# First attention in 64-row tiles, with its turns of keys and queries in another order

## What was changed

Queries are rotated before they are transposed, as the keys are: VectorE makes the products with cosine and sine, GpSimd adds them, TensorE transposes two heads at once and ScalarE copies them with the scale. A head then has 64 rows, in queries and keys, and one product of 320 columns with the mask replaces five smaller ones of 128 rows. The ring of three key slots becomes two. The transposes of keys and queries ("turns") go one to each of the eight steps, and the side work of VectorE, GpSimd and ScalarE has another order. The epsilon of the local layer norm is added on VectorE.

```diff
-    wqs = sb("wqs", [P, H0, P])
+    wq = sb("wq", [P, H0 * DH])
-    csT = sb("csT", [P, N])
-    qT = sb("qT", [P, 2, H0, P])
-    KT = sb("KT", [P, H0, RING * P])
-    KG = sb("KG", [P, H0, NSEG])
+    qT = sb("qT", [P, 2, PAIRS, P])
+    KT = sb("KT", [P, PAIRS, KROW])
...
+        def q(n, np_, half):
+            if half == 0:
+                pe.wait_ge(rot_products, 2 * n + 1)
+            else:
+                pe.wait_ge(e0_done, n + 1)
+            pe.matmul(ps_r[:, :], xT[:, np_, :], wq[:, half * 512:half * 512 + 512],
+                      start=True, stop=True).then_inc(q_ready, 1)
...
+        def side_turn(t, p):
+
+            pe.wait_ge(turn_copied, 8 * t + p + TURNS)
+            if p in (0, 2, 3):
+                keys_turn(t, max(p, 1))
+            elif p in (1, 4):
+                query_turn(t, {1: 2, 4: 3}[p])
+            elif p == 7:
+                keys_turn(t + 1, 0)
+            else:
+                query_turn(t + 1, p - 5)
...
             for a in range(2):
-                h = 2 * p + a
                 pe.matmul(bank[:, a, 0:KEYS], identb[:, :], masks[:, bass.ds(w, 1), a, :].rearrange("p a k -> p (a k)"),
                           start=True, stop=False)
-                for k, slot in enumerate(slots):
-                    at = LOCAL[a] + k * P
-                    pe.matmul(bank[:, a, at:at + P], qT[:, par, h, :], KT[:, h, bass.ds(slot * P, P)],
-                              start=False, stop=False)
...
+                rows = slice(DH * a, DH * a + DH)
+                at = (KLOC, 0)[a]
+                if a == 0 and p % 2 == 0:
+                    pe.wait_ge(turn_copied, 8 * t + {0: 3, 2: 4, 4: 6, 6: 8}[p])
+                if a == 0 and p == 0:
+                    pe.wait_ge(kg_copied, t + 1)
+                mm = pe.matmul(bank[:, a, 0:KEYS], qT[rows, par, p, :], KT[rows, p, at:at + KEYS],
+                               start=False, stop=True)
             mm.then_inc(scores_ready, 1)
...
@@ TensorE, the steps of a tile
                 for p in range(PAIRS):
-                    if p == 5:
-                        logit_turn(n)
-                    scores(t, par, p, slots, t % WIN)
-                    if p:
-                        seg_scores(t, par, p)
-                    if p == 1:
+                    scores(t, par, p, t % WIN)
+                    if p == 0:
+                        kv(n, np_, 0, i + par)
+                    elif p == 1:
                         kv(n, np_, 1)
...
+                    if p == 4:
+                        logit_turn(n)
+                    elif p == 5:
+                        pk_turn(n)
                     elif p == 6:
                         seg_sums(n)
...
+                        turn(t, p - 1, (t, p))
+                    if p == 0:
+                        q(n, np_, 0)
+                    elif p == 4:
+                        q(n, np_, 1)
+                    elif p == 2 and not is_first(t):
+                        out_proj(t - 1, np_)
+                    elif p == 7:
+                        seg_turn(n)
...
@@ GpSimd, the steps of a tile
+                    norm(t, p)
+                    if p == 0:
                         add_halves(n, 0)
+                    elif p == 1:
+                        add_halves(n, 1)
+                        weigh(n)
+                    elif p == 2:
+                        add_query(n, 0)
                     elif p == 3:
+                        deviation(n)
+                    elif p == 4:
                         keep_values(t, par, 1)
...
                     elif p == 5:
                         gain(n, 0)
...
+                        add_query(n, 1)
+                    elif p == 6:
+                        seg_deviation(n)
                         gain(n, 1)
...
+                    elif p == 7:
                         keep_values(n, 1 - par, 0)
...
@@ VectorE, the steps of a tile
+                    maxima(t, p)
+                    if p == 0:
+                        rotate(n, w, 0)
+                    elif p == 1:
+                        rotate(n, w, 1)
+                    elif p == 2:
+                        mark = own.done(stats(n, 1))
+                    elif p == 4:
+                        seg_shift(n, own)
                     elif p == 5:
+                        seg_weights(n)
+                    elif p == 6:
+                        add_bias(n, 0)
                     elif p == 7:
...
+                        seg_keys(n, own)
                     recips(t, p)
...
+                    if p == 0:
+                        rotate_query(n, w, 0)
+                    elif p == 1:
                         stats(n, 0)
                     elif p == 2:
...
+                        variance(n, own, mark)
                     elif p == 3:
...
+                        if not is_first(t):
+                            residual(t - 1)
+                        logits(n)
                     elif p == 4:
...
+                        rotate_query(n, w, 1)
+                        seg_probs(n, own)
                     elif p == 5:
...
+                        normalise(n, 0, own)
+                        normalise(n, 1, own)
                     elif p == 6:
+                        seg_variance(n, own)
+                    elif p == 7:
+                        copy_segments(n, n % WIN)
                         add_bias(n, 1)
```

More of the change, by code:

```diff
@@ L32 @@
 LOCAL = (0, NSEG)
-RING = 3
+KROW = 2 * P + 2 * NSEG
+KLOC = NSEG
+KSEG = (NSEG + 2 * P, 0)
+TURNS = 3
 E, F = 8, 512
@@ L154, in layer0_attention @@
     q_ready = sem("q_ready")
[L155 removed]
+    q_products = sem("q_products")
+    qr_done = sem("qr_done")
     wl_done = sem("wl_done")
@@ L277, in kv, with logit_turn @@
             else:
-                pe.wait_ge(rot_products, 2 * n + 1)
+                pe.wait_ge(q_products, 2 * n + 1)
             pe.matmul(ps_r[:, :], xT[:, np_, :], wkv[:, half * 512:half * 512 + 512],
                       start=True, stop=True).then_inc(kv_ready, 1)
-        def q(n, np_, quad):
-            if quad == 0:
+        def q(n, np_, half):
[5 more added lines that the diff above has]
+                      start=True, stop=True).then_inc(q_ready, 1)
+        def logit_turn(n):
+            pe.wait_ge(logit_done, n + 1)
+            if is_first(n) or (isinstance(n, int) and n == 1):
                 pe.wait_ge(rot_products, 2 * n + 2)
             else:
[L287 to L295, removed]
                 pe.wait_ge(res_done, n - 1)
-            else:
-                pe.wait_ge(q_done, 4 * n + 4)
-            pe.transpose(ps_r[0:H0, 0:P], logit[:, :], ident[:, :]).then_inc(logit_turned, 1)
+            pe.transpose(ps_g[0:H0, 0:P], logit[:, :], ident[:, :]).then_inc(logit_turned, 1)
         def pk_turn(n):
             pe.wait_ge(pk_done, n + 1)
-            pe.matmul(ps_r[:, 0:H0], pk[:, :], ident[0:H0, 0:H0], start=True, stop=True).then_inc(pk_turned, 1)
+            pe.wait_ge(q_products, 2 * n + 2)
+            pe.matmul(ps_g[:, 0:H0], pk[:, :], ident[0:H0, 0:H0], start=True, stop=True).then_inc(pk_turned, 1)
         def seg_sums(n):
@@ L313, in keys_turn @@
         def keys_turn(n, j):
[L315 to L318, removed]
+            pe.wait_ge(vst_done, 2 * n + j // 2 + 1)
             for k in range(2):
@@ L322, in keys_turn, with query_turn @@
                                   ident[:, :])
-            mm.then_inc(keys_ready, 1)
+            mm.then_inc(turn_ready, 1)
+        def query_turn(n, j):
+            pe.wait_ge(qr_done, 2 * n + j // 2 + 1)
+            for k in range(2):
+                h = 4 * j + 2 * k
+                mm = pe.transpose(ps_k[:, k * P:(k + 1) * P], qr[:, h:h + 2, :].rearrange("p h d -> p (h d)"),
+                                  ident[:, :])
+            mm.then_inc(turn_ready, 1)
+        def side_turn(t, p):
[8 more added lines that the diff above has]
+                query_turn(t + 1, p - 5)
         def seg_turn(n):
             pe.wait_ge(gk_done, n + 1)
-            pe.transpose(ps_r[:, 0:P], gk[:, :, :].rearrange("p a d -> p (a d)"), ident[:, :]).then_inc(gk_turned, 1)
+            pe.transpose(ps_g, gk[:, :, :].rearrange("p a d -> p (a d)"), ident[:, :]).then_inc(gk_turned, 1)
         def out_proj(t, par):
-            if not (isinstance(t, int) and t == TILES - 1):
-                pe.wait_ge(q_done, 4 * t + 12)
+            if isinstance(t, int) and t == TILES - 1:
+                pe.wait_ge(kg_copied, TILES + 1)
+            else:
+                pe.wait_ge(rot_products, 2 * t + 6)
             pe.wait_ge(o_copied, 4 * t + 4)
@@ L335, in out_proj, with scores @@
             mm.then_inc(proj_ready, 1)
[L337 to L340, removed]
+        def scores(t, par, p, w):
             if p >= 2 or not is_first(t):
@@ L345, in scores, with turn @@
             for a in range(2):
-                h = 2 * p + a
                 pe.matmul(bank[:, a, 0:KEYS], identb[:, :], masks[:, bass.ds(w, 1), a, :].rearrange("p a k -> p (a k)"),
```

(127 more changed lines are left out.)

101 lines of the change are left out of this document (26 added, 75 removed).

## The program it belongs to

```python
q = heads(x @ Wq)
kv = heads(x @ Wkv)
q = _apply_rotary(q, emb) * SCALE            # t*cos + rotate_half(t)*sin
kv = _apply_rotary(kv, emb)
lq = q.reshape(bh, windows, W, DH)
lkv = _look_around(kv.reshape(bh, windows, W, DH), -1.0)      # window before, own window
lkv = _layernorm(lkv, ln_local_g, ln_local_b)
lsim = jnp.einsum('bwid,bwjd->bwij', lq, lkv)
gkv = kv.reshape(bh, nseg, S, DH)                             # S = 16
pkv = jax.nn.softmax(gkv @ Wproj, axis=-2)
gkv = _layernorm(jnp.einsum('bnsd,bnsr->bnrd', gkv, pkv), ln_global_g, ln_global_b)
gsim = jnp.einsum('bnd,brd->bnr', q, gkv)
...
attn = jax.nn.softmax(concat([gsim, lsim]) with masks, axis=-1)
out = attn @ concat([gkv, lkv])
return heads_back(out) @ Wout + bout
```

## The kernel as it stood

| what | value |
|---|---|
| median of 3 runs | 2537.79 us |
| the profiled execution | 2534.41 us, span 2532.6 us |
| TensorE busy, whole span | 2162.4 us (85%) |
| VectorE, ScalarE, GpSimd busy | 1745.0, 1274.4, 1049.8 us |
| from 700 to 1000 us, inside the first attention | TensorE busy 279.33, VectorE 198.31, ScalarE 165.58, GpSimd 194.43 us; granted clock 0.99 |
| VectorE maxima of a pair, from 300 to 1000 us | 817 ns each |
| ScalarE exponentials of one head, and reading its sum | 523 and 196 ns |
| GpSimd multiplication for one head | 630 ns |
| ScalarE copy of transposed probabilities | 703 ns |

### Its profile

The page is one execution under the profiler, slowest core; times in us unless marked ns, Lnnn a source line. Parts: engine busy times, 40 slices in busy tenths (PEclk is TensorE's granted clock), DMA queues, the critical chain, the costliest instruction groups (busy, mean ns, idle before and its releaser), DMA issues. The chain is left out here.

```text
span 2532.6 us, 49965 instructions
## 1 busy us (share of the span) xinstructions
PE 2162.4 (85%) x15162; PEld 1450.3 (57%) x15162; DVE 1745.0 (69%) x4280; ACT 1274.4 (50%) x2668; POOL 1049.8 (41%) x1574
## 2 busy tenths in 40 slices
PE   3999999999999999999956489999999999976575
PEld 2787877877877777878733243333333333335343
DVE  3666666666766666666647589999989999724454
ACT  1555555555555565555521016676666667730232
POOL 3766756666666666666633300000000000014565
PEclk9999999999999999999967659999999999975799
DMA  3011110110110110110111331121121120021111
GB/s 120 24 46 36 31 45 27 41 45 23 44 45 23 44 45 22 45 45 22 45 48 66 84 50 18 20 34 19 24 29 19 24 29 2 2 116 46 55 49 34
DMA packets 102920, 100.43 MB, mean 40 GB/s; under 512 B 48309, under 2 KB 89144, under 8 KB 102176
## 3 DMA queue, kind: packets, MB, share of 16 engines
q1 hardware_dynamic: 98160, 87.60, 13.9%
q0 software_dynamic: 4656, 11.49, 1.5%
HBM read 48.53 MB, written 50.46 MB: 39 GB/s over the span
## 5 line engine op out<-in xcount | busy, mean ns | idle before, releaser
L1489 DVE TENSOR_REDUCE cmax<-ps_q 128x1 f32<-128x512 f32 x1024 | 640.3, 682 | 71.2 <-PE ps_q L1377 70.8
L1341 ACT ACTIVATE pT<-ps_t 128x1024 f32<-128x1024 f32 x512 | 495.9, 1023 | 291.1 <-PE ps_t L1394 291.0
L476 ACT ACTIVATE pr<-ps_s,nmax 128x320 f32<-128x320 f32 x512 | 265.5, 523 | 415.5 <-DVE nmax L765 414.1
L1377 PE MATMUL ps_q<-ka,qa 62*128 62x512 f32 x1024 | 396.9, 494 | 53.9 <-DMA ka<-parts_dram 27.1
L1377 PEld LDWEIGHTS ps_q<-ka,qa 62*128 62x128 f32 x1024 | 165.2, 191 | 390.7 <-DVE cmax L1489 328.8
L594 POOL TENSOR_SCALAR pr<-pr,prec 128x320 f32<-128x320 f32 x512 | 316.1, 629 | 0.0
L1314 POOL COPY vg<-v 128x36 f32<-128x36 f32 (+1 forms) x128 | 20.8, 221 | 695.4 <-PE ps_o L1405 695.1
L351 PE MATMUL ps_s<-KT,qT 128*128 (+1 forms) x2048 | 307.9, 277 | 0.0
L351 PEld LDWEIGHTS ps_s<-KT,qT 128*128 128x128 f32 x2048 | 283.1, 192 | 19.4 <-issue 13.0
L554 POOL TENSOR_TENSOR spare<-spare 128x1 f32<-128x1 f32 x321 | 104.9, 327 | 417.2 <-DVE prec L770 414.8
L1405 PE MATMUL ps_o<-pT,vg 128*32 128x512 f32 x2048 | 274.1, 607 | 0.5 <-ACT pT L1341 0.3
(11 more groups left out here) (246 smaller groups left out, 3418.3 us busy)
## 6 DMA issues: line engine op xcount, KB each, us to landing
rows_dram<-blank SPq DMA_DIRECT2D x32, 1032.0 KB, 5.7
gV<-gk_dram SPq DMA_DIRECT2D x66, 128.0 KB, 2.9
parts_dram<-part SPq DMA_DIRECT2D x16, 512.0 KB, 3.1
qa<-parts_dram SPq DMA_DIRECT2D x128, 64.0 KB
ka<-parts_dram SPq DMA_DIRECT2D x128, 64.0 KB
w<-in_w SPq DMA_DIRECT2D x2, 2048.0 KB, 10.5
xT<-in_xT SPq DMA_DIRECT2D x34, 64.0 KB, 4.8
b<-in_b SPq DMA_DIRECT2D x1, 2048.0 KB, 17.2
```

Of the source, the lines that this page charges most:

```text
L476: e = act.activation(pr[:, p % 2, a * KEYS:(a + 1) * KEYS], ps_s[p % 2][:, a, 0:KEYS], ACT.Exp, bias=nmax[:, p % 2, a:a + 1], scale=1.0, a ...
L1341: act.activation(pT[:, step % 2, 2 * k:2 * k + 2, :], ps_t[k][:, :, :], ACT.Exp, scale=SCALE1).then_inc(t_exp, 1)
L1377: pe.matmul(ps_q[bank(s, (kind, c))][:, :], qa[r, hg, a // 2, k * P:(k + 1) * P], ka[r, hg, a // 2, h * 512:(h + 1) * 512], start=True, st ...
L1489: dve.tensor_reduce(cmax[:, a, k, h:h + 1], ps_q[bank(s, (kind, c))][:, :], AX.X, ALU.max, negate=True).then_inc(unit_read, 1)
```

## Timing with the edit

The edit hardly moved the run time (+0.43%).

The changed kernel takes 2549.49 us, the median of 6 runs (2543.09 to 2550.2); the kernel before takes 2537.28 us in the runs beside it. The ratio is 1.0043, with a 95% interval of 1.003 to 1.0056. The profiled execution took 2549.56 us, its span is 2547.8 us.

What follows compares the result with a forecast made beforehand. TensorE was to lead the first attention, with VectorE's side work also on the path. Each tile loses 2.1 us, 1.5 returning as waits: 32 times 0.6 is 19, plus 7 at the start; 2538 less 26 is 2512 us, range 2468 to 2545.

Steps and rivals of the forecast that it cites:

- TensorE gets less to do: First attention: 2.1 us a tile come off TensorE, 1.2 from scores at about 1.4 us a pair, 0.9 from queries.
- VectorE keeps its work: First attention: VectorE's work stays, with rotating queries at 3.0 us replacing four products of 0.69 us.
- The late steps: In each first-attention tile, VectorE's path takes 5.6 us for the fifth step, 5.2 for the sixth, over TensorE's roughly 4.1.
- The wait at the tile's end: TensorE's 1.4 us wait for segment keys becomes about 2 us or more, for segment keys and key copies.
- The start: At the kernel's start, 1 MB less is loaded, an estimated gain of 7 us.
- The way to the other side: Fifth and sixth steps cost VectorE and GpSimd 1 us a tile more than counted: about 2545 us; slower given 0.16.

## Looking back

### Why the prediction was wrong

The prediction said 2512 us, faster, by a gain of 26 us, with a range of 2468 to 2545. The kernel took 2549.5 us, slower by 12. The main cause is two costs that no term of the sum had. VectorE, which is on the path together with TensorE, was stretched by GpSimd operations that the new order put beside its own; and TensorE, with less to do and a wait of 2.32 us in place of 1.43 at the end of a tile, had its granted clock halved for 5.6 us of every tile on average.

With two GpSimd operations moved away from VectorE's (the second query sum one step earlier, the second multiplication by the gain held back until the segment keys are done), and nothing else changed, the kernel took 2461.8 us, 88 us less. With TensorE's wait filled by nine useless products, and nothing else changed, it took 2501.4 us, 48 us less. With both moves and five such products it took 2433.5 us. So the change holds a gain of 4% (ratio 0.9601), and these two costs ate more than all of it.

- **TensorE gets less to do.** Right in kind, too small in size. The forecast was 2.1 us a tile: 1.2 from scores, at 1.4 us a pair, and 0.9 from queries. Scores took 1.10 us a pair, not 1.4, which alone is 3.6 us a tile in place of 1.2. I had added up two products of 64 rows one behind the other at 0.57 us each. The masks stand ahead of both, the second product starts 0.01 us behind the first, and the two together took 0.74 us (611.64 to 612.38 in the changed kernel), so they overlap. The Trainium skill, "TensorEngine Tiling (Array Packing)", section "Theoretical Speedup", gives up to two times for a dimension of 64 or less; here it is 1.5 for these two products (1.14 to 0.74). The queries took what I had given them, about 2.9 us: two projections of 0.86 and 0.97 us and eight transposes, 0.27 us for two.
- **VectorE keeps its work.** This step failed. It kept the work but not the time: I took every duration from the kernel before, where these operations ran alone or held the GpSimd operation that they met (its multiplication of probabilities for a pair took 2.07 us beside the normalisation, and 1.04 elsewhere). VectorE's busy time in a tile went from 25.5 to 29.0 us. Scaling the segment keys went from 0.31 to 1.25 us, one operation of the variance from 0.19 to 1.30, the two bias additions from 0.69 to 1.22 each, and the halves of the normalisation from 2.47 to 3.24 together: 3.9 us. The query rotation that I had counted, 3.0 in place of 2.8 us, came as forecast. The two GpSimd sums of 1.28 us that I named took 1.26 us each; I counted them as GpSimd's own and not as a block on VectorE.
- **The late steps.** I gave 5.6 us for the fifth step (query rotation and segment probabilities) and 5.2 for the sixth (normalising), and saw the danger there. From one maxima to the next they took 4.83 (616.15 to 620.98) and 5.24 us (620.98 to 626.22), no more than I had given. The loss came behind them: 4.39 and 5.24 us for the seventh and eighth, with the stretched bias addition in one and the stretched scaling in the other, and then 6.3 us for the first step of the next tile, behind the slow projection.
- **The wait at the tile's end.** I said that TensorE would wait about 2 us or more for the segment keys and their copy, in place of 1.4; it was 2.32 and 0.42 us. But I priced it as idle time alone, and this step failed too. Behind it TensorE's clock was at 0.50 for 3 to 7 us, the first projection took 2.00 us where it took 0.91, and VectorE stood 1.34 us for it. No term of the sum had this. In the kernel before, the wait of 1.4 us stood in a stage whose clock was 0.99.
- **The start.** The start was to give 7 us by 1 MB less of loads; the first transpose of segment keys in the loop came 6.9 us earlier. The size was right; that the loads gave it was not tried.
- **The way to the other side.** I had put it at 2545 us, by 1 us a tile more for VectorE and GpSimd in the fifth and sixth steps. The time was close by luck, for those two steps took no more than I had given. The tile took 38.95 us on average and not the forecast 37.4, and three terms that this path did not name add up to about that: 1.8 us of stretched operations and about 2 us of clock, less 2.4 us that TensorE's scores saved beyond the forecast. A slower kernel was given too small a chance, 0.16, because the sum had no term for two engines slowing each other, in a change that gave one of them more to do and moved the work of both.

How far the two causes can be told apart: the moves of GpSimd were worth 88 us, and 68 us where TensorE's wait was filled in both kernels. Filling was worth 48 us without the moves and 28 us with them. The tiles that ran at a granted clock of 1.00 throughout separate the two: 36.9 us with the filling alone, 36.0 with either move alone, 35.1 with both moves, and 38.0 in the kernel before. So the two stretched operations cost 1.8 us a tile, 57 us in all, and the clock cost the changed kernel about 2 us a tile (38.95 on average against 36.9), some 65 us in all. The stretching is only a part of why the clock fell: with both moves the wait was down to 1.3 us, and the clock still fell in 17 of 31 tiles.

The order of VectorE's work was the same in the kernel of 2433.5 us, so that order did not by itself make the change slower. Whether another order would be faster is not settled: with half of the normalisation moved behind the next maxima the kernel took 2560.8 us, 11 more, but the moved operation then ran beside a GpSimd one and took 1.64 us in place of 0.90. What the changed kernel's two other stretched places cost (the variance beside GpSimd's weighting, the normalisation beside its multiplication of probabilities) was not tried.

### What to carry to other kernels

A duration from the old trace holds only while the same neighbours run. When a change gives work to GpSimd or moves it, lay the new timelines of GpSimd and VectorE beside each other: here an addition, a subtraction and a scaling of VectorE on SBUF, the shortest of 0.2 us, ended only behind the GpSimd operation under which they started, while reads of PSUM and the layer norm's statistics did not. The mend can be one line, the GpSimd operation put where VectorE reads PSUM or waits. When TensorE gets less to do but still has to wait for others in one place, look at the granted clock behind that place before counting the gain; if useless products in the wait make the kernel faster, the wait costs more than its own length.

### What the runs showed of the hardware

- An operation of VectorE of 128x16 elements, 0.19 us by itself, took 1.30 us when it started under a GpSimd operation of 2.36 us, and ended 0.04 us behind it; one of 128x64, 0.31 us by itself, took 1.25 us under one of 1.27. Reading PSUM, a product of 128x512 that started under a GpSimd operation of 2.92 us kept its 0.69 us. Eight statistics of the layer norm, with one input in SBUF, ran beside the one of 2.36 us and ended 1.29 us ahead of it.
- GpSimd is held as well: in the kernel before, its multiplication of probabilities for a pair took 2.07 us beside VectorE's normalisation and 1.04 us elsewhere. In the changed kernel its gain multiplication took 1.69 us beside VectorE's normalisation and 1.27 us elsewhere, and with half of that normalisation moved behind the next maxima its query sum took 1.71 us beside VectorE's in place of 1.26.
- Two float32 products of 64 rows and 320 columns, on different halves of the rows, started 0.01 us apart and took 0.74 us together.
- Nine products of no use in TensorE's wait took 48 us off the kernel: the clock from 300 to 1000 us went from 0.93 to 0.98 and the projection behind the wait from 2.00 to 1.06 us.
- With the wait shortened from 2.32 to 1.39 us by the later gain multiplication, the clock still fell in 26 of 31 tiles (a projection of 1.96 us, clock 0.95 over the stretch). In the kernel before, a wait of 1.43 us in a denser tile was followed by full clock in 25 of 31. Ahead of the shortened wait stood two more, of 1.25 us for the copy of probabilities and 0.53 us for GpSimd; which of them matter was not tried.
